# Parted stores, a router index from the logits, and two moves in the attention loop of a fused block

## The edit

There are four parts. Each store of four sequences is made of two transfers, tokens 0 to 63 and tokens 64 to 68, and the last group is stored as two sequences, then one, then one. The router's index is found by `max_index` on the logits in PSUM, not on the probabilities; the gate is 1 / (sum of exponentials), since the largest exponential is exp(0); the index is sent to one partition ahead of the gate; VectorE loads the register of sequence 0 alone before its first weight copy; TensorE's eight fillers around it become three. In the attention loop, for odd i, the first half of the copy for sequence 1 of pair i - 1 stands ahead of the exponentials of pair i. In the last iterations the fillers stand behind the transposes of the left-over rows, and are two instead of four for odd i.

```diff
+            def store(seqs):
+                for tokens in (slice(0, QM), slice(QM, T)):
+                    sp.dma_start(out[seqs, tokens, :].rearrange("b t n -> t b n"), res[tokens, seqs, :])\
+                        .then_inc(stored, 16)
-            with sp.Fori(0, NG) as i:
+            with sp.Fori(0, NG - 1) as i:
                 sp.wait_ge(out_done, i * G + G)
-                sp.dma_start(out[ds(i * G, G), :, :].rearrange("b t n -> t b n"), res[0:T, ds(i * G, G), :])\
-                    .then_inc(stored, 16)
-            sp.wait_ge(stored, 16 * NG)
+                store(ds(i * G, G))
+            for b, n in ((B - G, 2), (B - 2, 1), (B - 1, 1)):
+                sp.wait_ge(out_done, b + n)
+                store(slice(b, b + n))
+            sp.wait_ge(stored, 32 * (NG + 2))
...
-            pool.wait_ge(r_dve, 10)
+            pool.wait_ge(r_dve, 6)
...
-            def probs_out(i, s):
+            def probs_out(i, s, halves=range(2)):
...
-                for f in range(2):
+                for f in halves:
                     act.copy(prob[...], ps[...]).then_inc(prob_cp, 1)
...
                     probs_out(i - 1, 0)
+                if i % 2 == 1:
+                    probs_out(i - 1, 1, range(1))
                 if i < NPAIR:
                     exps(i)
...
-                    probs_out(i - 1, 1)
+                    probs_out(i - 1, 1, range(i % 2, 2))
...
-                if i >= NPAIR - 3:
-                    fill(4 if i % 2 else 2, 5)
                 if i % 2 == 1:
                     transpose_left(g)
+                if i >= NPAIR - 3:
+                    fill(2, 5)
...
-            fill(4, 1)
-            pe.wait_ge(r_dve, 9)
-            nc.tensor.matmul(ps[:, 4, 0:B], gate_col[:, :], ident[0:B, 0:B], start=True, stop=True)
+            pe.wait_ge(r_dve, 5)
             nc.tensor.matmul(ps[0:1, 5, 0:B], idx_col[:, :], ident[0:B, 0:B], start=True, stop=True)\
+                .then_inc(r_bcast, 1)
+            fill(3, 1)
+            pe.wait_ge(r_dve, 8)
+            nc.tensor.matmul(ps[:, 4, 0:B], gate_col[:, :], ident[0:B, 0:B], start=True, stop=True)\
                 .then_inc(r_bcast, 1)
...
-            fill(4, 1)
             pe.wait_ge(zT_cp, KC * (NG + 2))
-            pe.wait_ge(r_dve, 10)
+            pe.wait_ge(r_dve, 6)
...
             nc.vector.max(top[:, :], ps[0:B, 0, 0:EXPERTS]).then_inc(r_dve, 1)
             dve.wait_ge(r_dve, 2)
+            nc.vector.max_index(pidx[:, :], top[:, :], ps[0:B, 0, 0:EXPERTS]).then_inc(r_dve, 1)
             nc.vector.tensor_scalar(ntop[:, :], top[:, 0:1], -1.0, None, ALU.mult).then_inc(r_dve, 1)
+            dve.wait_ge(r_dve, 3)
+            nc.vector.tensor_scalar(idx_col[:, :], pidx[:, 0:1], float(EXPERTS - 1), None, ALU.min)\
+                .then_inc(r_dve, 1)
+            dve.wait_ge(r_bcast, 1)
+            nc.vector.tensor_copy(idx[:, :], ps[0:1, 5, 0:B]).then_inc(r_dve, 1)
             dve.wait_ge(r_act, 1)
             nc.vector.reciprocal(exr[:, :], exs[:, :]).then_inc(r_dve, 1)
...
             dve.wait_ge(r_dve, 7)
+            nc.vector.tensor_copy(gate_col[:, :], exr[:, :].to_broadcast([B, P])).then_inc(r_dve, 1)
...
-                if b % LOADED == 0:
-                    picked.update(load_experts(mybir.EngineType.DVE, b, b + LOADED))
+                if b == 0:
+                    picked.update(load_experts(mybir.EngineType.DVE, 0, 1))
+                elif b == 2 or b % LOADED == 0:
+                    picked.update(load_experts(mybir.EngineType.DVE, b, b // LOADED * LOADED + LOADED))
...
-            dve.wait_ge(r_dve, 11)
+            dve.wait_ge(r_dve, 6)
             dve.wait_ge(l_wall, 16)
             pick(0, 0)
+            dve.wait_ge(r_bcast, 2)
+            nc.vector.tensor_copy(gate[:, :], ps[:, 4, 0:B]).then_inc(r_dve, 1)
             pick(2, 2)
+            dve.wait_ge(r_dve, 9)
```

More of the change, by code:

```diff
@@ L152, in early_fusion @@
         exr = sb("exr", [B, 1])
-        pr = sb("pr", [B, EXPERTS])
-        ptop = sb("ptop", [B, 8])
         pidx = sb("pidx", [B, 8], U32)
@@ L585, in _ @@
                                scale=colp[:, 0, k:k + 1]).then_inc(zT_cp, 1)
-            act.wait_ge(r_dve, 3)
+            act.wait_ge(r_dve, 4)
             act.activation(ex[:, :], ps[0:B, 0, 0:EXPERTS], ACT.Exp, bias=ntop[:, :], accum_out=exs[:, :])\
@@ L1159, in _ @@
             dve.wait_ge(r_dve, 2)
+            nc.vector.max_index(pidx[:, :], top[:, :], ps[0:B, 0, 0:EXPERTS]).then_inc(r_dve, 1)
             nc.vector.tensor_scalar(ntop[:, :], top[:, 0:1], -1.0, None, ALU.mult).then_inc(r_dve, 1)
+            dve.wait_ge(r_dve, 3)
[3 more added lines that the diff above has]
+            nc.vector.tensor_copy(idx[:, :], ps[0:1, 5, 0:B]).then_inc(r_dve, 1)
             dve.wait_ge(r_act, 1)
             nc.vector.reciprocal(exr[:, :], exs[:, :]).then_inc(r_dve, 1)
[L1163 to L1168, removed]
-            dve.wait_ge(r_dve, 7)
[L1171 to L1176, removed]
+            dve.wait_ge(r_dve, 7)
+            nc.vector.tensor_copy(gate_col[:, :], exr[:, :].to_broadcast([B, P])).then_inc(r_dve, 1)
             def finish(b, t):
```

## The computation

```python
h = concat([tokenised(x), txt], axis=1)                    # (32, 69, 256)
h = h + attention(layernorm(h))                            # causal, softmax over keys, then w_proj
z = layernorm(layernorm(h)) * ln_g + ln_b
z_bn = batchnorm(mean(z, axis=1))                          # (32, 256)
probs = softmax(z_bn @ Wr + br)                            # (32, 8)
idx = argmax(probs)
gate = probs[idx]
y = relu(z @ W_down[idx] + b_down[idx]) @ W_up[idx] + b_up[idx]
out = h + y * gate
```

## Baseline

| | |
|---|---|
| median of 3 runs | 239.84 us (239.74 to 240.19) |
| profiled execution, its own time | 240.92 us |
| its span in the trace | 239.2 us |
| TensorE matmul busy | 209.0 us, 87% |
| VectorE busy | 159.0 us, 66% |
| ScalarE busy | 122.9 us, 51% |
| GpSimd busy | 95.5 us, 40% |
| mean granted TensorE clock | 0.984 |

### Profiler output for the unedited kernel

The page is one execution under the profiler, slowest core; times in us unless marked ns, Lnnn a source line. Parts: engine busy times, 40 slices in busy tenths (PEclk is TensorE's granted clock), DMA queues, the critical chain, the costliest instruction groups (busy, mean ns, idle before and its releaser), DMA issues.

```text
span 239.2 us, 6882 instructions
## 1 busy us (share of the span) xinstructions
PE 209.0 (87%) x2660; PEld 152.0 (64%) x2660; DVE 159.0 (66%) x352; ACT 122.9 (51%) x261; POOL 95.5 (40%) x232
## 2 busy tenths in 40 slices
PE   2988898989899899899899997987879999999870
PEld 2665676767677687587587675776757765555430
DVE  6483667379589788968968968577742654566550
ACT  0227427575576747846848658647672522233220
POOL 6573155345715816735654572172250002111200
PEclk9999999999999999999999999999979999999996
DMA  6982020036100010010010010010010110112221
GB/s 200 366 292 88 4 88 4 4 121 233 30 16 3 13 37 3 7 41 3 0 43 10 3 33 14 3 31 20 0 34 14 48 27 0 47 64 73 72 67 60
DMA packets 10381, 13.23 MB, mean 55 GB/s; under 512 B 1902, under 2 KB 8558, under 8 KB 10222
## 3 DMA queue, kind: packets, MB, share of 16 engines
q1 hardware_dynamic: 9086, 11.36, 14.7%
q10 hardware_dynamic: 1264, 1.44, 1.9%
HBM read 8.28 MB, written 2.26 MB: 44 GB/s over the span
## 4 chain that ended last, share of the span: by engine, by line
PE 54%; DVE 20%; ACT 12%; issue 8%; DMA 1%; DVEq 1%; ACTq 0%
PE ps L616 10%; PE ps L899 7%; ACT prob L488 5%; PE ps L693 5%; PE ps L759 5%; PE ps L886 5%; DVE mx L997 5%; DVE dif L1005 4%; PE ps L643 3%; PE ps L730 3%; PE ps L791 3%; PE ps L686 2%; PE ps L647 2%; PE ps L711 2%; DMA wt<-in_wtok 1%
## 5 line engine op out<-in xcount | busy, mean ns | idle before, releaser
L373 POOL TENSOR_TENSOR dif<-dif,rc 128x512 f32<-128x512 f32 x32 | 32.9, 1049 | 55.0 <-DVE rc L1031 55.0
L488 ACT COPY prob<-ps 64x512 f32<-64x512 f32 x64 | 37.5, 586 | 29.1 <-PE ps L730 27.9
L997 DVE TENSOR_REDUCE mx<-ps 128x16 f32<-128x1024 f32 x16 | 19.6, 1225 | 23.0 <-PE ps L693 23.0
L616 PE MATMUL ps<-wt,xin 128*128 128x256 f32 x108 | 28.3, 416 | 5.5 <-DMA wt<-in_wtok 4.5
L616 PEld LDWEIGHTS ps<-wt,xin 128*128 128x128 f32 x108 | 21.4, 205 | 10.0 <-DMA wt<-in_wtok 4.5
L411 POOL COPY wsel<-wall 128x129 f32 x16 | 6.3, 393 | 43.9 <-DVE gate L1176 19.8
L598 ACT ACTIVATE hid<-ps,wsel 64x69 f32<-64x69 f32 x32 | 9.9, 314 | 25.8 <-PE ps L886 25.8
L1029 DVE TENSOR_REDUCE total<-dif 128x16 f32<-128x1024 f32 x16 | 19.5, 1217 | 5.2 <-ACT dif L514 5.2
L514 ACT ACTIVATE dif<-dif 128x1024 f32<-128x1024 f32 x16 | 16.9, 1057 | 11.5 <-DVE dif L1005 11.5
L730 PE MATMUL ps<-ident,dif 128*128 128x128 f32 x128 | 20.3, 281 | 2.5 <-issue 2.5
L791 PE MATMUL ps<-wt,ident 128*128 128x256 f32 x86 | 22.1, 399 | 0.0
(11 more groups left out here) (171 smaller groups left out, 384.4 us busy)
## 6 DMA issues: line engine op xcount, KB each, us to landing
xin<-in_patches SPq DMA_DIRECT2D x8, 384.0 KB, 5.5
out_rows<-res SPq DMA_DIRECT2D x8, 276.0 KB
res<-h SPq DMA_DIRECT2D x64, 32.0 KB
wall<-in_experts SPq DMA_DIRECT2D x1, 1540.0 KB, 9.0
h<-in_txt SPq DMA_DIRECT2D x7, 128.0 KB, 4.4
wt<-in_wtok ACTq DMA_DIRECT2D x3, 256.0 KB, 3.6
xin<-in_patches SPq DMA_DIRECT2D x3, 128.0 KB, 3.9
posb<-in_pos_rows SPq DMA_DIRECT2D x1, 256.0 KB, 5.4
```

The costliest lines, as they stand in the source:

```text
L373: pool.tensor_tensor(at, at, by.unsqueeze(3).to_broadcast([P, HQ, 2, QM]), ALU.mult).then_inc(norm_done, 1)
L488: act.copy(prob[0:QM, b % PS, f * HH:(f + 1) * HH, 0:QM], ps[f * QM:(f + 1) * QM, xp_bank(i, s), :].rearrange("p (h q) -> p h q", q=QM))\
L616: last = nc.tensor.matmul(ps[:, bank, 0:C], xin[:, n % XS, k, :], wt[:, k, :], start=(k == 0), stop=(k == KX - 1))
L997: nc.vector.tensor_reduce(mx[:, :].rearrange("p (r c) -> p r c", r=HQ), ps[:, 0:HQ, 0:4 * QM].rearrange("p r (c k) -> p r c k", k=QM), AX_ ...
```

## On the chip

The edit saved 4.6% of the run time.

The changed kernel took 229.07 us (228.59 to 229.57, 4 runs), the kernel before 240.01 us beside it: a ratio of 0.954, 95% interval 0.952 to 0.957. The span fell from 239.2 to 227.4 us; the profiled execution of the kernel before was a longer one (240.92 us), so the spans differ by 11.8 us and the medians by 10.9. In this document a median is taken over all executions of a kernel and a ratio over its fast ones, as a few executions were slow.

What follows compares the result with a forecast made beforehand. Three stretches, each with its own limit, were added: attention 4.2 us, router 1.6 and stores 3.5, together 9.3 us; 239.84 - 9.3 = 230.5 us, range 228.4 to 233.2.

Steps and rivals of the forecast that it cites:

- 4.2 us in the attention loop: Attention loop: 2.4 us from pairs up to 11, 1.5 in pair 13, 0.6 in pair 15; 4.2 kept of 4.5.
- 1.6 in the router: Router: first expert product starts near 197.3 instead of 198.94, after TensorE's three fillers, gate and register loads; 1.6 us.
- 3.5 in the stores: End of the span: one sequence left and 64 rows over all DMA engines shorten the 7.5 us by 3.5 us.
- of which 276 KB at 72 GB/s take 3.8: From the start of the last addition to the end, 7.5 us: moving 276 KB was said to take 3.8.
- one copy fits into the idle time ahead of the exponentials: Odd pairs up to 11: one ScalarE copy fits the 0.77 us gap; about 0.48 us each, 2.4 for five pairs.
- 1.5 us in pair 13: Pair 13: four fillers of 1.92 us precede the left-over transposes; with two fillers behind them about 1.5 us goes.
- 0.6 us in pair 15: Pair 15, attention loop: the shorter row of copies gives 0.6 us.
- the 0.3 that I had held back: Attention: 4.2 kept of a sum of 4.5 us, since VectorE or GpSimd may take over in places.
- The slower end that I named: Small transfers each costing a full fixed landing in one queue, and a lower clock through the experts: about 245 us; slower 0.02.

## Review

### Why the prediction was right, and where it missed

I forecast 230.5 us (228.4 to 233.2) from three terms, 4.2 us in the attention loop, 1.6 in the router, 3.5 in the stores. Measured were 229.07 us against 240.01. Below, the expert stage is the time from the first expert product to the start of the last addition into `res`, and the tail the time from there to the end of the span.

**Main cause of the outcome: the stores, 5 of the 11 us.** Each store of four sequences was one transfer of 69 rows (tokens), and it ran on about 3 of the 16 DMA engines. The windows view of the kernel before, 233 to 237 us, shows the DMA share and GB/s last:

```profile
233.00:237.00 4.00, 0.00 (x0) 0.00 (x0) 0.00 (x0) 0.00 (x0) 0.00 (x0) 0.76 0.20 72
```

0.20 of 16 engines is 3.2. All compute is over there, and the transfers still go on. With tokens 0 to 63 in one transfer and 64 to 68 in another, bursts use up to 9 tenths of the engines at over 200 GB/s. The Trainium skill, page "DMA: Bandwidth & Descriptors", section "Why a DMA increments its semaphore by 16 and not by 1", says that the number of engines is the largest one up to 16 that divides the slowest dimension of both sides. By that rule 69 rows get 3 engines and 64 get 16; the trace agrees, with 3 packets in flight 76% of the time before, and 15 or 16 in 55 to 64% of each burst of four sequences with the stores changed. With the stores alone changed, the kernel took 234.91 us beside 240.46, the tail fell from 7.51 to 3.61 us and the expert stage from 32.75 to 31.32.

**The step that failed: "of which 276 KB at 72 GB/s take 3.8".** I took the last store for the tail's load, so that one sequence in place of four would do part of the work. In fact all eight stores were one unbroken stream, 33.5 us from the first packet to the last: a store was issued every 4.03 us on average, and its data took 4.07 (32.53 us for all eight when they were held back until the last addition), so a backlog was left at the end. Storing the last group in smaller pieces without parting them at token 64 left the tail at 8.35 us, and the kernel took 241.88 us beside 240.22, slower. Without the parting the pieces gain nothing; the parting without the pieces was not tried.

That my 3.5 us came near the measured 3.8 is luck. I put most of it down to the smaller last piece, and the rate had to lift the backlog first. Nor does the term add up as I wrote it: 3.8 less 0.3 for the data and 0.3 for another issue is 3.2, not 3.5, and 276 KB (282,624 bytes) at 72 GB/s take 3.9. The pieces have a price, too: SyncE issued its last six transfers without a break in 3.38 us, until 225.92, while the last addition was over at 224.15. Of the 3.73 us that are left of the tail, 1.77 pass between the end of that addition and the end of the last issue.

**The term that I did not have: 1.1 us in the expert stage.** VectorE and TensorE each load the indices of their experts four at a time. VectorE's three loads that fell into the stores of the kernel before took 1.68, 1.15 and 1.69 us; with all stores held back until the end they took 0.96 each, and the stage took 31.28 us instead of 32.75. With the stores alone changed it was 31.32, with the router alone changed 32.63. So this gain belongs to the stores. In the full change it was 31.62: the last of TensorE's loads took 1.39 us there, beside a burst. Its loads after (ns min/median/max):

```profile
L208 PEldq TENSOR_LOAD <-idx x4: 997/1096/1388, 190.8 to 213.1; - x4
```

**Attention: right, but for pair 15.** I said that one copy fits into the idle time ahead of the exponentials and 0.48 of its 0.59 us comes through, limited by the input transposes. I counted five odd pairs up to 11; there are six. Measured were 0.49 in each of five and 0.32 in the first, and the input copies now start when those transposes end. I expected 1.5 us in pair 13 from the fillers; it was 1.55, with the fillers moved alone 1.21 and with the copy alone nothing, so the last 0.3 us need both.

I expected 0.6 us in pair 15 from the shorter row of copies. It gave nothing: with the copy alone changed it took 17.57 us from that pair's maxima to the last residual addition, with the stores alone 17.57. The step that failed is that ScalarE's copies end last there. They did in the profiled execution of the kernel before, whose granted clock was 0.76 from 175 to 182 us:

```profile
172.14 0.59 ACT prob L488
...
172.75 0.73 ACT prob L498 x2
```

With the attention loop as before and a granted clock of 1.00 (stores alone changed), the chain already went over VectorE's sums and statistics and GpSimd's refinement of the root to the transposes:

```profile
177.56 0.20 POOL rsc L331
...
177.79 0.75 DVE zh L1081 x2
...
178.58 0.65 PE ps L792 x4
```

After the full change it is the same chain:

```profile
173.50 0.20 POOL rsc L329
...
173.73 0.74 DVE zh L1082 x2
...
174.52 0.72 PE ps L792 x4
```

A copy that ends earlier on ScalarE shortens nothing there. Two other kernels with ScalarE's old row of copies, whose granted clock was 0.76 and 0.66 from 175 to 182 us, had the copies on the chain like the kernel before. The 0.53 us by which the profiles before and after differ behind pair 15 (18.15 and 17.62) goes with the clock: three other kernels with the old attention loop took 17.57 at 1.00. The changed kernel had a low stretch too (0.89 from 160 to 175 us, third from the end in the row), which fell mostly on VectorE's and GpSimd's work:

```profile
160.00:175.00 15.00, 12.44 (x208) 9.83 (x208) 8.97 (x19) 10.84 (x22) 6.47 (x14) 0.89 0.06 17
```

Against the kernel with the stores alone changed the attention part of the change is worth 4.3 us (160.32 to 156.04). That this is near the 4.2 that I kept of 4.5 is in part luck: the sixth pair's 0.3 and the 0.3 that I had held back stood in for pair 15's 0.6.

**Router: right.** I expected the first expert product at 1.6 us less, bounded by TensorE's three fillers, the gate's product and its register loads. It was 1.82 less, 1.79 with the router alone changed. VectorE's weight copy came 2.25 us earlier against the maximum, and 0.4 of that went into waiting for TensorE, as foreseen. The gate's product ended at 191.92 and TensorE's register load at 191.99, so the two bounds are nearly even: fewer fillers alone would hardly bring more.

**Sum.** 4.3 + 1.8 + 1.1 + 3.8 is 11.0 us; 240.01 - 229.07 is 10.9. The time came out 1.4 us below the forecast: 1.1 from the expert stage, 0.3 from the tail, 0.2 from the router and 0.1 from attention, less 0.2 because the kernel before took 240.01 us and not 239.84 beside it. The slower end that I named did not come: the pieces cost issue time alone, and the clock was 0.989 over the span.

### What to carry to other kernels

When a DMA view shows a steady rate far under what the same chip moved elsewhere, count the engines first (share times 16) and look at the number of rows: groups of 69 rows took 4.1 us each for what transfers of 64 and 5 rows did in about 1.5. Ask of a tail whether the queue is draining the last piece or a backlog; in the second case smaller last pieces only add issues. Read a chain also from a profile in which the clock did not fall: the copies behind the last pair ended last only where it had. A copy that fills an engine's idle time ahead of a long instruction is free only if its input is ready by then, and pays only up to the next chain, which is to be read for each stage by itself (0.49, 1.55 and 0 us here).

### What the runs showed of the hardware that I had not expected

- Store traffic slows the loading of registers from SBUF, which is not a DMA of the kernel: four values took VectorE 0.96 us with no store running (1.20 the first time) and 1.15 to 1.69 beside the flat 72 GB/s. With bursts it was 0.96 again, as VectorE's loads fell between them; of TensorE's, one beside a burst took 1.39 and not 1.00.
- Issuing a transfer took SyncE a median of 0.25 us in the kernel before (69 rows) and of 0.53 in the one after: 0.63 for most of those of 64 rows and four sequences, 0.33 for most of those of 5 rows. With eight unparted stores issued in a row the third to the eighth took 3.1 to 3.5 us each.
- A store's 1 KB packet took 0.046 us at its engine with 3 engines at work and a median of 0.071 with 16. So five times the engines gave about three times the rate: four sequences went out in 1.5 us, 188 GB/s on average, against 4.1 us.
